# Two of the second group's five input transfers issued by ScalarE on its own queue

## What was changed

SyncE skips parts 1 and 3 of the second group (tiles 8 to 16 and 24 to 32). ScalarE issues them on its own queue: part 1 behind its check of the first group's transfer 4, part 3 behind its check of transfer 5, each after the same waits for cast and checked tiles that SyncE had.

```diff
+BY_ACT = {1: 4, 3: 5}
...
             for r in range(1, FULL):
                 for c, (a, b) in enumerate(PARTS if r == FULL - 1 else WHOLE_PARTS):
+                    if r == 1 and c in BY_ACT:
+                        continue
                     tiles_free(r, b)
                     sp.dma_start(x_ring[:, GC * a:GC * b],
                                  x_main[r, :, a:b].rearrange("p t n -> p (t n)")).then_inc(x_landed[c], 16)
...
                 sum_low(k % 2, GC * a, GC * b, low_sums[:, k:k + 1])
+                for c, behind in BY_ACT.items():
+                    if k == behind:
+
+                        c0, c1 = WHOLE_PARTS[c]
+                        act.wait_ge(converted, c1 // UT)
+                        act.wait_ge(checked, sum(f < c1 for f, _ in FIRST))
+                        act.dma_start(x_ring[:, GC * c0:GC * c1],
+                                      x_main[1, :, c0:c1].rearrange("p t n -> p (t n)")).then_inc(x_landed[c], 16)
```

## What the kernel has to compute

```python
w = w_in @ W_ft + b_ft                      # (1024, 5128) @ (5128, 128)
b = b_in @ W_ft + b_ft
l0 = us * concatenate([w, b], axis=1) + them * concatenate([b, w], axis=1)
l0 = clip(l0, 0, 1)
l1 = clip(l0 @ W1 + b1, 0, 1)               # 256 -> 32
l2 = clip(l1 @ W2 + b2, 0, 1)               # 32 -> 32
return l2 @ Wo + bo                         # 32 -> 1
```

## The kernel as it stood

| | |
|---|---|
| time, median of 3 runs | 118.67 us (118.62 to 118.77) |
| the profiled execution | 118.4 us, span 116.5 us |
| TensorE, busy | 94.3 us (81%) |
| VectorE, busy | 79.3 us (68%) |
| ScalarE, busy | 78.4 us (67%) |
| SyncE's queue, time of its packets | 91.5% of 16 engines' span |
| ScalarE's queue, time of its packets | 0.5% |
| 9.1 KB on ScalarE's queue at the start, issue to landing | 5.9 us |
| chain that ended last | transfers 50%, TensorE 25%, VectorE 16% |

### One profiled run, no edit

The page is one execution under the profiler, slowest core; times in us unless marked ns, Lnnn a source line. Parts: engine busy times, 40 slices in busy tenths (PEclk is TensorE's granted clock), DMA queues, the critical chain, the costliest instruction groups (busy, mean ns, idle before and its releaser), DMA issues.

```text
span 116.5 us, 1574 instructions
## 1 busy us (share of the span) xinstructions
PE 94.3 (81%) x516; PEld 72.1 (62%) x516; DVE 79.3 (68%) x151; ACT 78.4 (67%) x69; POOL 4.9 (4%) x15
## 2 busy tenths in 40 slices
PE   0049257898888895999989697999999999999952
PEld 0045044676555583767568465676689889899941
DVE  1349372999999997472844698466658954696661
ACT  0333061958759594875959669596998878799910
POOL 1266000000000000000000000000000000000000
PEclk9999955589999999999999999999999999999999
DMA  3999999999999999999999999999999999999100
GB/s 65 417 455 408 436 439 427 439 411 433 433 439 411 427 433 419 439 416 439 416 439 416 439 427 427 422 413 416 433 408 425 422 416 430 405 405 380 62 0 7
DMA packets 5278, 44.84 MB, mean 385 GB/s; under 512 B 612, under 2 KB 1144, under 8 KB 2072
## 3 DMA queue, kind: packets, MB, share of 16 engines
q1 hardware_dynamic: 5048, 44.57, 91.5%
q10 hardware_dynamic: 224, 0.19, 0.5%
HBM read 44.75 MB, written 0.00 MB: 384 GB/s over the span
## 4 chain that ended last, share of the span: by engine, by line
DMA 50%; PE 25%; DVE 16%; issue 5%; SPq 2%; ACT 0%; DVEq 0%; ACTq 0%
DMA x_ring<-x_main 50%; PE ft L286 12%; PE ft L287 10%; DVE x_unit L389 8%; DVE w_low L383 3%; DVE by_side L379 1%; DVE w_high L382 1%; SPq L196 1%; PE bc L297 1%; DVE mixed L415 1%; PE bc L307 1%; SPq L195 1%; PE bc L311 1%; DVE by_side L408 1%; PE bc L314 1%
## 5 line engine op out<-in xcount | busy, mean ns | idle before, releaser
L237 ACT ACTIVATE low_copy<-x_ring 128x2048 uint8<-128x2048 uint16 (+6 forms) x34 | 75.1, 2208 | 30.0 <-DMA x_ring<-x_main 27.0
L286 PE MATMUL ft<-x_unit,w_high 128*128 128x512 f32 (+1 forms) x200 | 71.8, 375 | 11.5 <-DVE x_unit L389 11.1
L389 DVE CAST x_unit<-x_ring 128x1024 fp32r<-128x1024 f32 (+3 forms) x85 | 54.0, 681 | 21.5 <-DMA x_ring<-x_main 15.1
L287 PE MATMUL ft<-x_unit,w_low 128*128 128x512 f32 (+1 forms) x200 | 68.5, 358 | 0.0
L286 PEld LDWEIGHTS ft<-x_unit,w_high 128*128 128x128 f32 x200 | 39.1, 196 | 24.9 <-issue 7.9
L287 PEld LDWEIGHTS ft<-x_unit,w_low 128*128 128x128 f32 x200 | 39.2, 196 | 4.5
L294 PE MATMUL ft<-xr_sb,small_sb 32*128 32x512 f32 (+1 forms) x10 | 2.1, 946 | 7.3 <-DMA xr_sb<-x_rem 7.3
L383 DVE TENSOR_TENSOR w_low<-w_sb,by_side 128x512 fp32r<-128x512 f32 x10 | 6.8, 684 | 0.0
L379 DVE TENSOR_SCALAR by_side<-w_sb 128x512 uint32<-128x512 uint32 x10 | 4.2, 419 | 3.3 <-DMA w_sb<-w_main 3.3
L237 ACT ACTIVATION_READ_ACCUMULATOR low_copy<-x_ring 128x1 f32 (+1 forms) x34 | 6.4, 187 | 0.0
L294 PEld LDWEIGHTS ft<-xr_sb,small_sb 32*128 32x128 f32 x10 | 1.2, 313 | 7.4 <-issue 7.3
(11 more groups left out here) (24 smaller groups left out, 15.1 us busy)
## 6 DMA issues: line engine op xcount, KB each, us to landing
x_ring<-x_main SPq DMA_DIRECT2D x13, 2048.0 KB, 21.1
x_ring<-x_last SPq DMA_DIRECT2D x7, 1024.0 KB, 18.6
x_ring<-x_main SPq DMA_DIRECT2D x4, 1024.0 KB, 16.4
w_sb<-w_main SPq DMA_DIRECT2D x1, 2048.0 KB, 11.0
x_ring<-x_last SPq DMA_DIRECT2D x1, 768.0 KB, 20.1
x_ring<-x_last SPq DMA_DIRECT2D x2, 384.0 KB, 20.5
x_ring<-x_last SPq DMA_DIRECT2D x1, 640.0 KB, 20.2
w_sb<-w_main SPq DMA_DIRECT2D x1, 512.0 KB, 4.1
```

The costliest lines, as they stand in the source:

```text
L237: nc.scalar.activation(low_copy[:, buf, 0:b - a], low, ACT.Copy, accum_out=place).then_inc(checked, 1)
L286: nc.tensor.matmul(bank, w_high[:, w0 + t], x[:, t], start=False, stop=False)
L287: mm = nc.tensor.matmul(bank, w_low[:, w0 + t], x[:, t], start=False, stop=stop and t == tiles - 1)
L389: nc.vector.tensor_copy(x_unit[:, buf, 0:b - a], x_ring[:, a:b]).then_inc(converted, 1)
```

## Forecast, written ahead of the run

Transfers were taken to bound the kernel. A lag of 5 + 4.5 = 9.5 us, less at most about 9 us, left 1 to 2 us, nearly none without the clock's fall; 1.0 us was expected: 119.7 us, range 118.2 to 122.0.

## On the chip

The edit cost 1.5% of the run time.

The changed kernel took 120.40 us (median of 6 runs, 119.23 to 120.95), beside 118.65 us of the kernel before (118.16 to 118.77): a ratio of 1.0152, interval 1.0121 to 1.0183, so 1.75 us slower.

The account below looks back on a forecast made before the run.

Parts of the forecast that it names:

- Slower, by about 1 us: Whole kernel: 1.0 us slower, 119.7 us, range 118.2 to 122.0; chances slower 0.53, within 0.2% 0.29, faster 0.18.
- The transfers bound this stretch, and no byte or issue is saved: Transfers into the kernel: 2 MB lands every 4.9 us, TensorE needs 3.7 us; the change takes nothing off the path.
- Halves of the rate: While both queues run: they share the rate, ScalarE's 2 MB take 9.8 us, and SyncE's transfers ahead run at half rate.
- Part 0 about 5 us late: Second group's first part lands about 5 us late, so TensorE idles about 5 us near 40 to 48 us.
- The clock's fall: After TensorE's stop: if the clock falls again, about 9 us at half clock lose some 4.5 us of work.
- The sum: TensorE's lag: 5 + 4.5 = 9.5 us, less at most about 9 us made good; 1 to 2 us remain.
- a slack of 1.2 us for each transfer: Until 80 us: at most 1.2 us made good per transfer, seven or eight transfers, about 9 us, less in small layers.
- What remains goes to the end: From 79.71 us the chain holds only TensorE and VectorE, so the remaining 1 to 2 us reach the end.
- Two queues carrying more than one: Rival, while both queues run: 5% more rate over 20 us, 1 us less, 117.6 us; chance of faster 0.18.

## Afterwards

### Why the prediction was right, and which of its terms were off

The main cause of the measured 1.75 us: the transfers on ScalarE's queue no longer stand behind those that are needed first, take half of the rate from them, and the second group's part 0 lands at 47.1 instead of about 39.7 us. TensorE stops for 6.72 us, resumes at half clock, and has no wait left in which to make all of it good before the end. With TensorE's stop filled by 22 other matmuls, so that the clock stayed at full, the loss was 0.7% instead of the 1.3 to 1.5% measured for the change in two sessions; but part 0 happened to land 0.8 to 0.9 us earlier in that profile. With SyncE's queue alone, but an order in which part 0 landed at 47.8 us, the kernel lost 3.0%, and 2.0% with that stop filled as well.

The profiled executions put both on one scale, TensorE's lag behind the kernel before: at the biases that come at 53.13 us there, and at the last ones, at 111.04 us there (all in us).

| what was run | part 0's first matmul | late at the first biases | late at the last | execution longer than before (118.4) by |
|---|---|---|---|---|
| both transfers on ScalarE's queue | 47.94 | 7.30 | 2.63 | 2.55 |
| the same again | 47.81 | 6.51 | 1.85 | 1.95 |
| the same, stop filled by 22 matmuls | 47.05 | 5.27 | 0.59 | 0.64 |
| part 1 alone on ScalarE's queue | 46.39 | 5.11 | 0.43 | 0.45 |
| part 3 alone (the stop comes before part 1) | 41.47 | 6.76 | 2.06 | 2.04 |
| SyncE's queue alone, part 0 behind later parts | 48.67 | 7.72 | 3.02 | 2.96 |
| the same, stop filled by 30 matmuls | 48.73 | 6.92 | 2.25 | 2.29 |

In every row 4.7 us are made good between the two places, and what is left is the loss, within 0.1 us, with two queues or with one. So the late landing is the main cause and the second queue only the way in which it comes about. The clock adds 0.5 to 1.1 us, a quarter to under a half of the loss: the difference that a filled stop makes at the first biases, less that of part 0's start (1.24 - 0.76 and 2.03 - 0.89 us with two queues, 0.80 + 0.06 us with one).

- **Slower, by about 1 us: right in direction, too small.** The forecast was 119.7 us within 118.2 to 122.0 us; measured were 120.40 us.
- **The transfers bound this stretch, and no byte or issue is saved: right.** Between 40 and 50 us the data came at 421 GB/s, 424 before, and stopped at the same time.
- **Halves of the rate: right for what lands second, not for what is under way.** The prediction let the first group's last transfer run at half rate too, about 5 us late. It was 1 us late. With part 1 alone on the second queue, the transfer behind it took from 35.77 to 45.63 us, 9.9 us, twice 4.9 us. The Trainium skill, page "DMA: Bandwidth & Descriptors", section "Queues, rings and completion order", says that each DMA engine takes turns between the queues that have work for it, packet by packet; the 9.9 us agree. Why the transfer under way lost only 1 us, no run here shows.
- **Part 0 about 5 us late: mis-sized, it was 7.4 us.** Part 1 alone on the second queue made part 0 some 6 us late (45.5 us); with part 3 there too, issued at 35.75 us, part 0 was later by another 0.7 to 1.6 us (46.2, 47.0 and 47.1 us in three profiles). Part 3 alone left it 1 us late and made part 1 late instead (50.5 us). The two don't add.
- **The clock's fall: right that it may come, half as dear as said.** The prediction took 4.5 us of lost work. The first eleven matmuls of part 0 took 4.8 instead of 2.5 us (47.94 to 52.74 us), 2.3 us more, since most of them started 0.43 instead of 0.23 us apart. Part of that comes back as waits for VectorE at full clock: net it was the 0.5 to 1.1 us above. The prediction also had nearly all made good without the fall; with the stop filled, 0.7 us of loss remained, and 2.3 us in the order on SyncE's queue alone.
- **The sum:** in the profiled execution, the slowest of the six, TensorE begins part 0 at 47.94 instead of 41.00 us, 6.9 us late, and loses 2.3 us to the clock: 9.2 us against the forecast 9.5 us. That these agree is in part luck: the stop was forecast 2 us too short and the clock 2 us too dear. The last tile ends 2.6 us late (113.67 against 111.04 us, where the biases follow), so 6.6 us were made good. The prediction had 7.5 to 8.5 us made good from a slack of 1.2 us for each transfer, and that was too much. Recorded waits for casts that vanished are 3.84 us of it. The rest is pauses that the records don't show, as matmuls are recorded with 0.39 us and start 0.23 us apart: by the starts of the same matmuls the lag shrinks by 1.3 us where 1.07 us of waiting are recorded (65.87 us before), and by 0.4 us where none is (75.6 us before).
- **What remains goes to the end: right.** The chain of the kernel after holds no transfer behind 47.1 us, and TensorE no wait for casts; its lag of 2.96 us at the biases that come at 82.50 us before is still 2.63 us at the last ones.
- **Two queues carrying more than one: not seen.** The rate in the stretch with both was that of one.

The Trainium skill, page "TensorE: Matmul & The Clock Gate", section "Back-to-back issue gap", gives the gap of a single matmul of N columns as about N / 1.2 ns on the slower level of the clock and N / 2.4 + 2.5 ns on the faster; for 512 columns that makes an estimate of 427 and 216 ns, and the trace has 0.43 and 0.23 us. The 131 ns that the same section gives for a sustained stream of 512 columns are not reached here.

### What to carry to other kernels

Where one queue keeps the DMA engines full and several transfers deep, its order is a schedule: here a second queue added no rate (421 beside 424 GB/s) and let a later transfer overtake one that is needed sooner. Put on it only what is needed first, or nothing; the former was not tried here. Before moving a transfer, ask which one it will run beside and which engine waits for that one; and where the waiting engine is TensorE, count the stop and the matmuls at half clock behind it. The time to make them good is read from the starts of the matmuls: a slack of 1.2 us for each transfer gave too much (7.5 to 8.5 us), the recorded waits too little (3.84 us), and 6.6 us were made good.

### What was not expected of the hardware

- A transfer that was already running on SyncE's queue lost only 1 us to a new one on ScalarE's queue (35.69 against 34.71 us), while the one behind it took 11.4 us instead of 4.9 us, and 9.9 us with part 1 alone on ScalarE's queue. With part 3 alone on it, it was the same: the transfer under way was 1 us late, the next came 9.9 us after it (40.63 to 50.51 us on VectorE).
- ScalarE's issue came 0.06 to 0.07 us behind the start of an activation of 3.62 us, not behind its end. Placed after a check in the program, it ran beside that check.
- Stops of 5.09, 5.87, 6.72 and 7.76 us all left the granted clock at 0.50 when TensorE went on; the 1.30 us wait in the kernel before left it at 1.00. Of the resumed work, 7 to 10 matmuls were at the slower pace.
